# A fused cross-attention and MLP block: the first two score pairs move ahead of the last down chunk, and the row maxima move two chunks forward

**Trace summary.** The page is one execution under the profiler, slowest core; times in us unless marked ns, Lnnn a source line. Parts: engine busy times, 40 slices in busy tenths (PEclk is TensorE's granted clock), DMA queues, the critical chain, the costliest instruction groups (busy, mean ns, idle before and its releaser), DMA issues.

```text
span 452.8 us, 6254 instructions
## 1 busy us (share of the span) xinstructions
PE 392.6 (87%) x2312; PEld 305.6 (67%) x2312; DVE 293.2 (65%) x615; ACT 238.1 (53%) x338; POOL 172.8 (38%) x128
## 2 busy tenths in 40 slices
PE   0798296949999899979999899979997999799997
PEld 0577253527885589828885589738893799269886
DVE  8877068966677567675677577676546764665722
ACT  3144164457445754576545763576447644773452
POOL 7375515952362425263362327153204320441300
PEclk9999598868999699997999899979999899989999
DMA  8707478383104920185105910296007800300101
GB/s 270 259 19 178 103 177 222 77 200 99 56 15 108 193 57 1 30 187 115 51 4 117 197 44 1 48 191 142 1 2 170 189 1 2 83 0 1 47 1 46
DMA packets 25253, 41.98 MB, mean 93 GB/s; under 512 B 6521, under 2 KB 8621, under 8 KB 25223
## 3 DMA queue, kind: packets, MB, share of 16 engines
q1 hardware_dynamic: 25223, 41.59, 37.8%
HBM read 8.24 MB, written 4.19 MB: 27 GB/s over the span
## 4 chain that ended last, share of the span: by engine, by line
PE 67%; DVE 17%; ACT 7%; issue 4%; POOL 3%; DMA 1%; SPq 1%; ACTq 0%; POOLq 0%; DVEq 0%
PE scores L992 14%; PE scores L994 13%; PE scores L993 12%; ACT probs L515 4%; PE misc L1054 4%; PE misc L1056 4%; PE scores L1032 4%; DVE g_lo L773 3%; PE odd_heads L1042 2%; DVE stats L687 2%; DVE neg_max L788 2%; PE misc L994 1%; PE misc L992 1%; PE misc L993 1%; DVE mean_diff L694 1%
## 5 line engine op out<-in xcount | busy, mean ns | idle before, releaser
L788 DVE TENSOR_REDUCE neg_max<-misc 128x4 f32<-128x312 f32 x128 | 56.1, 478 | 73.6 <-PE misc L1056 73.4
L557 ACT ACTIVATE probs<-scores,fc_bias 128x512 f32<-128x512 f32 x64 | 44.2, 691 | 88.5 <-PE scores L994 88.3
L515 ACT ACTIVATE probs<-scores 78x1024 f32<-78x1024 f32 x64 | 61.8, 1014 | 34.5 <-PE scores L1032 34.3
L773 DVE TENSOR_TENSOR g_lo<-probs,g_hi 128x512 fp32r<-128x512 f32 x64 | 60.0, 942 | 24.8 <-ACT g_hi L563 24.8
L992 PE MATMUL scores<-fc_hi,g_hi 128*128 128x256 f32 x256 | 73.0, 285 | 1.0 <-DVE g_lo L773 1.0
L994 PE MATMUL scores<-fc_hi,g_lo 128*128 128x256 f32 x256 | 71.5, 279 | 0.0
L993 PE MATMUL scores<-fc_lo,g_hi 128*128 128x256 f32 x256 | 71.4, 279 | 0.0
L336 POOL TENSOR_TENSOR rstd<-var_eps,neg_half 128x4 f32<-128x4 f32 x16 | 17.0, 1060 | 114.8 <-DVE var_eps L704 114.8
L1032 PE MATMUL scores<-stack,k_stack 127*78 127x512 f32 x128 | 41.5, 432 | 19.6 <-ACT probs L515 10.5
L992 PEld LDWEIGHTS scores<-fc_hi,g_hi 128*128 128x128 f32 x256 | 48.0, 188 | 6.1 <-DVE g_lo L773 4.4
L992 PE MATMUL scores<-yt_hi,fc_hi 128*128 128x512 f32 x112 | 49.2, 440 | 1.3 <-ACT g_hi L563 0.8
(11 more groups left out here) (142 smaller groups left out, 814.6 us busy)
## 6 DMA issues: line engine op xcount, KB each, us to landing
stack<-mask_t SPq DMA_DIRECT2D x24, 624.0 KB
stack<-qt_hi SPq DMA_DIRECT2D x64, 128.0 KB, 3.7
x_all<-x SPq DMA_DIRECT2D x8, 512.0 KB, 5.8
stack<-qt_lo SPq DMA_DIRECT2D x32, 128.0 KB, 3.9
out<-x_all SPq DMA_DIRECT2D x7, 512.0 KB, 3.5
x_all<-fc_w SPq DMA_DIRECT2D x2, 1024.0 KB, 11.6
k_stack<-k_hi SPq DMA_DIRECT2D x32, 19.5 KB, 1.9
probs<-kv_w SPq DMA_DIRECT2D x1, 512.0 KB, 5.6
```

Source lines behind the costliest of these rows:

```text
L515: nc.scalar.activation(probs[0:MK, g % 2, 2 * (pr % 2):2 * (pr % 2) + 2, :], ST[pr % 2][0:MK, :, :], ACT.Exp, scale=SCALE).then_inc(s["exp ...
L557: nc.scalar.activation(g_full[c % 2], hidden(c), ACT.Gelu, bias=fc1_bias[:, c:c + 1]).then_inc(s["g_full_done"], 1)
L773: v.tensor_tensor(g_lo[:, c % GS, :], g_full[c % 2], g_hi[:, c % GS, :].bitcast(FP32), ALU.subtract).then_inc(s["g_lo_done"], 1)
L788: v.tensor_reduce(neg_max[:, tt, 4 * g:4 * g + 4], MISC[u % 2][:, 0:4 * MK].rearrange("p (h k) -> p h k", k=MK), AX.X, ALU.max, negate=Tru ...
```

**Starting point.**

- median of 3 runs: 454.45 us (450.06 to 454.81)
- the profiled execution's own time: 454.62 us
- its span: 452.8 us
- PE busy: 392.6 us (87%)
- DVE busy: 293.2 us (65%)
- ACT busy: 238.1 us (53%)
- POOL busy: 172.8 us (38%)
- mean granted TensorE clock: 0.932 of full speed

**Reference program.**

```
def _L0_xattn_ref(x, context, xa_mask, ...):
    xq = layer_norm(x, qn_w, qn_b)
    ctx = layer_norm(context, cn_w, cn_b)
    q = (xq @ q_w).reshape(B, N, H, D)
    kv = (ctx @ kv_w).reshape(B, M, 2, H, D)
    k, v = (kv[:, :, 0], kv[:, :, 1])
    attn = jnp.einsum('bnhd,bmhd->bhnm', q, k) * scale
    attn = jnp.where(xa_mask[:, None, :, :], neg, attn)
    attn = jax.nn.softmax(attn, axis=-1)
    out = jnp.einsum('bhnm,bmhd->bnhd', attn, v).reshape(B, N, C)
    x = x + (out @ proj_w + proj_b)
    h = layer_norm(x, n2_w, n2_b)
    h = jax.nn.gelu(h @ fc1_w + fc1_b, approximate=False) @ fc2_w + fc2_b
    return x + h
```

**Change tried.** Score pairs 0 and 1 of block i+1 are issued in `between(i)`, after down chunk 6 and before down chunk 7. Pair 1 uses the two PSUM banks of the value products, pair 0 the banks of the hidden chunks, and the high and low parts of GELU are stored side by side so that the first exponential overlays only what is already read. All maxima of the next block are computed one step sooner and transposed before `up(u, 7)`. On ScalarE the exponentials come before the copies and reciprocals of the attention stage. `newton(i, 0)` and the placing of the reciprocals go from `attend` to `between` on VectorE, and the mean and variance come from `bn_aggr` in place of seven small operations. In the opening the order of the row DMAs changes, and `fc1_offset` goes to `second`.

```diff
-            g_hi = under_probs.enter_context(nc.sbuf_tensor("g_hi", [P, GS, BLOCK], FP32R))
-            g_lo = under_probs.enter_context(nc.sbuf_tensor("g_lo", [P, GS, BLOCK], FP32R))
+            g_ring = under_probs.enter_context(nc.sbuf_tensor("g_ring", [P, GS, 2, BLOCK], FP32R))
...
-        VAL = [es.enter_context(nc.psum_tensor(n, [P, BLOCK], FP32)) for n in ("even_heads", "odd_heads")]
+        heads_psum = es.enter_context(nc.psum_tensor("heads", [P, 2, BLOCK], FP32))
+        VAL = [heads_psum[:, e, :] for e in range(2)]
...
+        def score_banks(pr):
+
+            return heads_psum if pr == 1 else ST[pr % 2]
...
             sp.wait_ge(s["sel_done"], 2)
+            sp.wait_ge(s["mask_t_done"], 1)
+            mask_of_group(0, 0)
+            mask_of_group(0, 1)
             sp.wait_ge(s["k_zeroed"], 2 * KC)
-            k_rows(0)
-            sp.wait_ge(s["mask_t_done"], 1)
-            for g in range(3):
-                sp.wait_ge(s["q_lo_done"], g // 2 + 1)
-                mask_and_q_rows(0, g)
+            k_rows_of_group(0, 0)
+            sp.wait_ge(s["q_lo_done"], 1)
+            q_rows(0, 0)
+            k_rows_of_group(0, 1)
+            q_rows(0, 1)
+            k_rows_of_group(0, 2)
+            k_rows_of_group(0, 3)
+            mask_of_group(0, 2)
             max_rows(0)
+            sp.wait_ge(s["q_lo_done"], 2)
+            q_rows(0, 2)
             attend_rows(0)
+            max_rows(1)
             sp.wait_ge(s["fc1_w_done"], KC)
             sp.wait_ge(s["fc1_bias_psum"], 1)
             load_x(4)
             load_x(5)
-            max_rows(1)
...
+
+            def first():
                 split_fc2()
                 add_bias(1, proj_bias, "xb_done")
-
-            def first():
                 scale_denominator(0, 0)
                 finish(0, 0)
...
                 scale_denominator(0, 1)
                 finish(0, 1)
-                build_kmax(1)
-                mask_rows(2)
                 o_low(0, 0)
                 o_low(0, 1)
+                mask_rows(2)
+                build_kmax(1)
...
                 pool.wait_ge(s["xn_done2"], i)
                 add_bias(i - 1, fc2_bias, "xb_done2")
                 scale_denominator(i, 0)
-                if i % 2 == 1 and 1 < i < BLOCKS - 1:
-                    build_kmax((i + 1) // 2)
-                finish(i, 0)
 
             def between(i, front, norm):
                 scale_denominator(i, 1)
+                finish(i, 0)
                 finish(i, 1)
                 o_low(i, 0)
                 o_low(i, 1)
@@ -458,9 +472,12 @@
                 if norm:
                     front_norm(i + 3)
                     add_bias(i + 3, proj_bias, "xb_done")
+                if i % 2 == 0 and i + 2 < BLOCKS:
+                    build_kmax((i + 2) // 2)
 
             def closing(i):
...
+                if pr == 0 and i > 1:
+                    act.wait_ge(s["g_lo_done"], FC * (i - 1))
+                nc.scalar.activation(probs[0:MK, g % 2, 2 * (pr % 2):2 * (pr % 2) + 2, :], score_banks(pr)[0:MK, :, :],
                                      ACT.Exp, scale=SCALE).then_inc(s["exp_done"], 1)
...
-                    act.wait_ge(s["chunk_done"], (FC - 2) * u + c - GS + 1)
+                    act.wait_ge(s["chunk_done"], (FC - 1) * u + c - GS + 1)
...
-                o_high(0, 1)
                 q_high(2, 0)
                 q_high(2, 1)
 
             def attend(i):
-                for pr in range(4):
+                exp_pair(i, 0)
+                exp_pair(i, 1)
+                if i == 1:
+                    o_high(0, 1)
+                for pr in range(2, 6):
                     exp_pair(i, pr)
                 even_numerators(i, 0)
-                exp_pair(i, 4)
-                exp_pair(i, 5)
-                x2_high(i - 1, 0)
-                reciprocal(i, 0)
                 exp_pair(i, 6)
                 exp_pair(i, 7)
+                x2_high(i - 1, 0)
                 x2_high(i - 1, 1)
+                reciprocal(i, 0)
                 even_numerators(i, 1)
                 reciprocal(i, 1)
...
                 gelus(u, 6)
+                max_rows(i + 1)
                 gelus(u, 7)
-                max_rows(i + 1)
...
-                dve.wait_ge(s["stats_done" + norm], TILES * i + TILES)
-                v.tensor_tensor(t["mean_sum"][:], t["stats"][:, :, 1], t["stats"][:, :, 4], ALU.add).then_inc(s["moments_done" + norm], 1)
-                v.tensor_tensor(t["mean_diff"][:], t["stats"][:, :, 1], t["stats"][:, :, 4], ALU.subtract).then_inc(s["moments_done" + norm], 1)
-                v.tensor_tensor(t["square_sum"][:], t["stats"][:, :, 2], t["stats"][:, :, 5], ALU.add).then_inc(s["moments_done" + norm], 1)
-                dve.wait_ge(s["moments_done" + norm], 3 * i + 3)
-                v.tensor_tensor(t["mean_diff"][:], t["mean_diff"][:], t["mean_diff"][:], ALU.mult).then_inc(s["diff_done" + norm], 1)
-                v.tensor_scalar(t["mean"][:], t["mean_sum"][:], 0.5, None, ALU.mult)
-                dve.wait_ge(s["diff_done" + norm], i + 1)
-
-                v.scalar_tensor_tensor(t["square_sum"][:], t["square_sum"][:], 4.0 / C, t["mean_diff"][:], ALU.mult, ALU.add) \
-                    .then_inc(s["var_done" + norm], 1)
-                dve.wait_ge(s["var_done" + norm], i + 1)
-                v.tensor_scalar(t["var_eps"][:], t["square_sum"][:], 0.25, EPS, ALU.mult, ALU.add).then_inc(s["mv_done" + norm], 1)
+                for tt in range(TILES):
+                    dve.wait_ge(s["stats_done" + norm], TILES * i + tt + 1)
+                    v.bn_aggr(t["mv"][:, tt, :], t["stats"][:, tt, :]).then_inc(s["moments_done" + norm], 1)
+                dve.wait_ge(s["moments_done" + norm], TILES * i + TILES)
+                v.tensor_scalar(t["var_eps"][:], t["mv"][:, :, 1], EPS, None, ALU.add).then_inc(s["mv_done" + norm], 1)
...
+                xt_low(2, 0)
+                xt_low(2, 1)
                 newton(0, 1)
                 place_reciprocals(0, 1)
-                xt_low(2, 0)
-                xt_low(2, 1)
+                dve.wait_ge(s["fc1_bias_psum"], 1)
+                dve.wait_ge(s["bias_in"], 48)
+                v.tensor_tensor(fc1_bias[:], ST[1][:, 0, 0:FC], fc1_bias_raw[:], ALU.add).then_inc(s["fc1_bias_done"], 1)
                 load_stats(3)
                 dve.wait_ge(s["xn_done"], 3)
                 moments(3, "")
@@ -908,44 +920,44 @@
                 odd_denominators(i, 0)
                 odd_numerators(i, 0)
                 x2_low(i - 1, 0)
+                x2_low(i - 1, 1)
                 even_denominators(i, 1)
-                newton(i, 0)
-                x2_low(i - 1, 1)
                 odd_denominators(i, 1)
                 odd_numerators(i, 1)
-                place_reciprocals(i, 0)
 
             def between(i, front, norm):
                 a = i + 1
                 u = i - 1
                 reduces(a, 0)
                 reduces(a, 2)
+                newton(i, 0)
+                place_reciprocals(i, 0)
+                if front:
+                    xt_low(i + 2, 0)
+                    xt_low(i + 2, 1)
+                reduces(a, 4)
                 g_low(u, 0)
                 newton(i, 1)
                 g_low(u, 1)
                 place_reciprocals(i, 1)
-                reduces(a, 4)
-                if front:
-                    xt_low(i + 2, 0)
-                    xt_low(i + 2, 1)
+                reduces(a, 6)
                 g_low(u, 2)
-                reduces(a, 6)
-                g_low(u, 3)
+                reduces(a, 8)
                 if norm:
                     load_stats(i + 3)
-                reduces(a, 8)
                 if front:
                     q_low(i + 2, 0)
+                g_low(u, 3)
+                reduces(a, 10)
+                if front:
+                    q_low(i + 2, 1)
+                reduces(a, 12)
                 g_low(u, 4)
                 if norm:
                     dve.wait_ge(s["xn_done"], i + 3)
                     moments(i + 3, "")
-                reduces(a, 10)
-                if front:
-                    q_low(i + 2, 1)
-                reduces(a, 12)
+                reduces(a, 14)
                 g_low(u, 5)
-                reduces(a, 14)
                 g_low(u, 6)
                 g_low(u, 7)
                 add_out(u, 0)
...
-            def scores(i, g, half_of):
-
-                if half_of == 0:
+            def scores(i, pr):
+
+                g = pr // 2
+                if pr % 2 == 0:
                     pe.wait_ge(s[f"rows_in{g}"], (64 if g < 3 else 48) * (i + 1))
-                    if g == 3:
-                        pe.wait_ge(s["last_max_rows_in"], 16 * (i + 1))
-                if g > 0:
-                    pe.wait_ge(s["exp_done"], PAIRS * i + 2 * g - 1 + half_of)
+                if pr == 0:
+                    pe.wait_ge(s["max_rows_in"], 16 * (i + 1))
+                    if i % 2 == 0:
```

(159 more changed lines are left out.)

8 lines of the change are left out of this document (3 added, 5 removed).

**Outcome.** Run time went down by 2.8%.

The changed kernel takes 440.48 us, the median of four runs (440.03 to 441.45), against 454.42 us for four runs of the kernel before. The ratio is 0.972, with a 95% interval from 0.966 to 0.978, so it is faster. In the profiled executions the span falls from 452.8 to 438.2 us, by 14.6 us.

The account below looks back on a forecast made before the run. The prediction took TensorE to bound the MLP and maxima stage and a chain through ScalarE the attention stage. From 454.4 us it took 12 for six stages and 4 for the opening, giving 438 us, between 427 and 449.

Parts of the forecast that it names:

- 12 us for six blocks: Six stages whose first scores move ahead of down chunk 7: net 2 us each, giving 12 us.
- Attention stage, idle time: Attention stage: earlier score pairs remove most of its 3.1 us idle time, some 2.5 us a block.
- Clock: Up products after the attention stage: the shorter TensorE wait keeps part of the clock, up to 2 us a block.
- The price in the MLP stage: Next stage: moved reciprocals run beside first GELUs, first g_lo stands behind more work; 1 to 2 us new TensorE waiting a block.
- The strongest way to a slower kernel: First GELUs wait for table and reciprocals, first g_lo 3.5 us late each stage, clock falls; 460 us; slower chance 0.05.
- The opening: Opening: shorter DMA list before the maxima's rows and fc1_offset moved away; 4 us less there and in the stage behind.

**Why the prediction was right, and which terms were off.**

**The direction and the size.** The forecast was 438 us, in a range from 427 to 449, by 12 us for six blocks and 4 us for the opening. Measured were 440.48 us. In the profiled executions the six blocks gave 11.1 us and the opening 5.7; the last stage, for which the forecast had no term, took 2.2 back. The blocks came out 0.9 us under their term and the opening 1.7 over its own, so that the sum is closer than its terms, and that is luck. It is luck too that a block comes to about 2 us as forecast: one price in it was too low, and the clock, which was put as an extra, carries most of the net.

**The main cause of the measured gain.** Of the 14.6 us by which the span fell, 10.9 are the same 2312 matmuls taking less time and 3.7 are idle time. In the six blocks TensorE was busy 8.9 us less, and the larger part of that, an estimated 8 us, is time no longer spent at the half clock level, 1.2 GHz: about 30 us of busy time before, about 13 us after. What set this off in the program is that two pairs of scores now run ahead of the last down chunk. The first exponential starts 1.02 us after the exponential table is loaded and not 3.31 us after, the chain of eight exponentials ends early enough, and the attention stage falls from 17.10 to 14.02 us in the block that was looked at closely. Of these 3.08 us, 2.48 were idle time that came back whole in the next stage (idle 0.22 us before, 2.70 after). What stays there is 1.88 us of busy time, 0.60 in the attention stage and 1.28 in the MLP stage. Before, the first up product of every MLP stage ran at half clock: in two blocks the first 4 us had a granted clock of 0.64 and 0.50, its matmuls followed each other by 0.43 us, and one behind the other took 0.63 us in the profile. After, six of the seven MLP stages begin at 2.4 GHz, with matmuls 0.23 us apart, and the half clock appears later and for a shorter time, or not at all.

**What is argued only.** Before, TensorE waited 2.25 us for the last exponential ahead of six of the seven MLP stages, and 1.6 us ahead of the other, and all seven began at half clock. After, six begin at full clock behind waits of 0.3 us. The other, the first of the program, begins at half clock, 5.5 us after a wait of 8.45 us had ended. That the clock stayed up at the stage's start because the wait went away fits this. But the new waits of 2.7 us ahead of down chunk 0 are longer than the old ones, and the clock fell at three of the four. The rows are of the four waits in order, the second row being one behind the first wait:

```profile
155.16 0.38 PE L1006 MATMUL scores<-fc_hi,g_ring 128*128 128x256 f32 x1 [2.68 <-DVE g_ring L785]
155.88 0.42 PE L1008 MATMUL scores<-fc_hi,g_ring 128*128 128x256 f32 x1
203.83 0.58 PE L1006 MATMUL scores<-fc_hi,g_ring 128*128 128x256 f32 x1 [2.70 <-DVE g_ring L785]
252.37 0.39 PE L1006 MATMUL scores<-fc_hi,g_ring 128*128 128x256 f32 x1 [2.70 <-DVE g_ring L785]
299.54 0.58 PE L1006 MATMUL scores<-fc_hi,g_ring 128*128 128x256 f32 x1 [2.70 <-DVE g_ring L785]
```

Behind the first wait the clock held for 0.6 us and then fell, so that products took 0.41 us in place of 0.28; at the second and the fourth it had fallen when the wait ended; at the third it held. No fall followed the waits of 1.75 and 1.05 us. Each of the three falls cost about 3.2 us of busy time at half clock, where the kernel before spent 4.2 to 5.8 us of it in each block. So the length of one wait doesn't decide it, and which waits cost clock is open. The four runs of the kernel after had mean granted clocks of 0.953 to 0.960, so the clock after is not that of one lucky execution; of the kernel before one execution has a trace (0.932), and its runs spread from 450.06 to 454.81 us, a third of the gain. The Trainium skill, page "TensorE: Matmul & The Clock Gate", section "What's actually happening", says that the clock has these two levels and follows how busy the engine has lately been, with a phase that the program doesn't set; the four waits of one length with two outcomes agree with that.

**Attention stage, idle time.** The step said that the stage would lose most of its 3.1 us of idle time, some 2.5 us. In the block looked at it lost 2.48. Right.

**Clock.** The step said that the shorter wait would keep part of the clock, worth up to 2 us a block. TensorE was busy 1.5 us less a block on average (0.9 to 2.6), mostly by the clock. That is within the step's bound, and more important than the step made it: it is most of the net gain, and was put as an extra. That the shorter wait did it is argued, not shown.

**The price in the MLP stage.** The step foresaw that the first `g_lo` would stand behind the moved reciprocals, copies and reductions, and put 1 to 2 us of new waiting on it. In the block looked at the stage was idle 2.48 us more; the new waits are 2.7 us in four of the six blocks, 1.75 and 1.05 in the other two, and 2.26 on average. The mechanism was right and its size too small. ScalarE runs the second reciprocal until 245.4 and then loads the GELU table for 1.28 us, so that the first GELU starts 2.6 us after its product is there; VectorE then waits for two copies that ScalarE makes after the second pair of GELUs, and does their low parts and two reductions (1.29 and 0.86 us) ahead of the `g_lo` that TensorE waits for. The step counted four reductions ahead of it; six stand there, of which four stood there before, so the new ones are the Newton step, the placing, two low parts and two reductions. The strongest way to a slower kernel, a low part 3.5 us late in each stage and a clock that falls there, is therefore partly what happened: the low part is 2.07 us later, the wait is 2.70 us, and the clock falls with it in three blocks of four.

**The opening.** The step expected 4 us less of waiting for the maxima's rows and in the stage behind it. The opening gave 5.7. The first score starts 8.37 us sooner. Of this 5.2 us are busy time, chiefly because `fc1_offset` (3.4 us in the timeline of before) now stands behind the scores, and 3.2 us are idle time: the wait for the maxima's rows fell from 9.12 to 4.91 us, and other waits grew by 1 us. The row DMA was issued 6.9 us sooner, as the two issues show, first before and then after:

```profile
47.55 0.83 SPq L244 DMA_DIRECT2D stack<-max_t  x1
```

```profile
40.64 0.81 SPq L251 DMA_DIRECT2D stack<-max_t  x1
```

Of the 8.37 us the stretch up to the first up product returned 2.69. Of this, 2.46 us are busy time, as `fc1_offset` now runs here (216 matmuls in place of 184), and only 0.23 are idle time. What the moved products gave ahead of the first score thus comes back here in good part. The stretch could have been shorter, since its longest wait, 8.45 us, comes from GpSimd's program order. The kernel after, timeline of GpSimd, and then what TensorE waited for:

```profile
83.47 1.90 POOL L357 TENSOR_TENSOR xn<-x_all,mv 128x1024 f32<-128x1024 f32 x1
85.45 1.89 POOL L364 TENSOR_TENSOR xn<-xn,rstd 128x1024 f32<-128x1024 f32 x1
87.31 2.34 POOL L369 TENSOR_TENSOR x_all<-x_all,proj_bias 128x1024 f32<-128x1024 f32 x1
89.60 1.02 POOL L352 TENSOR_TENSOR rstd<-var_eps,neg_half 128x4 f32<-128x4 f32 x1
```

```profile
PE misc L1013 <- DVE xn L737: 8.4, 1, 8.4
```

The variance of block 0 was there at 82.6, but the small power operation for it stood behind the work for block 3 and ran at 89.60. VectorE waited 7.44 us for it, and TensorE 8.45 us for VectorE. The order of these operations was the same before, when the variance came only after them; the longest wait of that stretch was then 5.20 us. No run shows what another order gives.

**The last stage.** The forecast had no term for it. It has no maxima and no query projection to fill TensorE, so the late GELU shows at once. The first GELU of that stage starts at 385.03, 4.1 us after the up product began, where before it started 3.5 us after (401.21 and 397.70), although the up product itself now runs at full clock. TensorE waited 2.37 us for `g_hi`, against 0.76 before:

```profile
386.35 0.50 PE L1006 MATMUL scores<-yt_hi,fc_hi 128*128 128x512 f32 x1 [2.37 <-ACT g_ring L582]
```

That is 1.6 us more; over the stretch the idle time grows by 1.4 us. Behind the wait matmuls at half clock appear (0.63 us at 390.37), and TensorE is busy 0.7 us longer, which makes up the rest of the 2.2 us.

**What to carry to other kernels.**

When two stages alternate and share their engines, work that is moved past the end of one lands at the start of the next: add up the idle time of both, since in four of the six blocks here the idle time that one stage lost, 2.48 us where it was measured, came back in the other. After a function table is switched, the engine that needs it should find its first input waiting; and the first result that the next stage's matmuls need should stand first in the program of the engine that makes it, ahead of copies and reductions that nobody awaits yet. The first of these is what this change did; the second follows from the new wait, and no run tried it. Count busy time by stretch beside idle time: 10.9 of the 14.6 us gained here were the same matmuls running in less time.

**What the runs showed of the hardware.**

TensorE waited 2.7 us at the same place of four successive blocks. At three of these waits the granted clock fell to half, at one it stayed full. The clock's cost can thus not be read off one wait.

An operation of VectorE that reads two tiles of SBUF took three times as long beside an addition of GpSimd. The last `g_lo` of a stage takes 2.19 or 2.20 us in four blocks of the kernel after, and 0.69 in the two in which GpSimd adds nothing beside it. It begins during the addition and ends half a microsecond after it, as the timelines of VectorE and GpSimd show:

```profile
227.04 2.19 DVE L785 TENSOR_TENSOR g_ring<-probs,g_ring 128x512 fp32r<-128x512 f32 x1 [2.46 <-ACT g_ring L582]
```

```profile
226.29 2.39 POOL L369 TENSOR_TENSOR x_all<-x_all,proj_bias 128x1024 f32<-128x1024 f32 x1
```

The Trainium skill, page "SBUF — State Buffer", section "Who interferes with whom", says that these two engines share one pair of ports as an exclusive lock; the 2.19 us against 0.69 agree. It costs little here: in the two blocks without the addition the first exponential still waits 0.77 us behind its table, for the scores, so 0.25 of the 1.02 us are due to it.
